# Attention scores of two heads on separate row tiles of TensorE, with the next pair's scores ahead of the odd step's transposes

### What is the reference?

```python
# L0, L3: 16 heads of 64, no mask.  L2: 16 heads of 16, with a mask.
q = split_heads(layernorm(x) @ Wq + bq)
k = split_heads(context @ Wk + bk)
v = split_heads(context @ Wv + bv)
scores = einsum('bhqd,bhkd->bhqk', q, k) / sqrt(head_dim)   # L0: not scaled
scores = where(mask, -1e15, scores)                          # L2 only
attn = softmax(scores, axis=-1)
x = x + einsum('bhqk,bhkd->bhqd', attn, v).merged() @ Wo + bo
# a mixture of experts or a feed-forward follows each attention
```

### What was edited?

The scores of two heads are made by `pair_scores`: for each half of the keys, the matmuls of the two heads alternate, each on its own 64 (L0, L3) or 32 (L2) rows of TensorE, into the two score buffers. L0 and L3 have three products (high with high, low with high, high with low), L2 two. Queries and keys need no copy on other rows, so the DMA copies and the zeroing of Q are gone, and the subtractions on GpSimd cover 128 rows at once. At odd steps TensorE waits until both score buffers are free, makes the scores of the next two steps and then the transposes of this step; VectorE and ScalarE copy the transposed blocks of an odd step out ahead of the fills' results. The small transposes of the reciprocal sums use the transpose form.

```diff
@@ -352,8 +352,8 @@
 
 
 
-                    Q = sb(nm + "_Q", [P, B, nh, TB], F32R, own)
-                    K = sb(nm + "_K", [P, B, 1 if att.twice else nh, 2, SK], F32R, own)
+                    Q = sb(nm + "_Q", [P, B, 1 if att.twice else 2, TB], F32R, own)
+                    K = sb(nm + "_K", [P, B, 2, SK], F32R, own)
                     q_raw = sb(nm + "_q_raw", [P, TB], F32, own)
                     k_raw = sb(nm + "_k_raw", [P, SK], F32, own)
                     if att.twice:
...
@@ -442,27 +436,13 @@
                         for b in range(B):
                             sp.dma_start(mraw[:, b * TTB:(b + 1) * TTB, :],
                                          a[nm + "_mask"][b].rearrange("(j p) s -> p j s", p=P)).then_inc(mask_loaded, 16)
-                    def copy_rows(b, n_split):
-
-                        sp.wait_ge(qk_split, n_split(1))
-                        for h in range(nh):
-                            sp.dma_start(Q[other_rows[h], b, h, :].bitcast(F32), q_low[own_rows[h], :].bitcast(F32)).then_inc(qk_copied, 16)
-                        for n in range(SK // N):
-                            sp.wait_ge(qk_split, n_split(n + 2))
-                            for h in range(nh):
-                                part = K[:, b, h, :, n * N:(n + 1) * N].bitcast(F32)
-                                sp.dma_start(part[other_rows[h]], part[own_rows[h]]).then_inc(qk_copied, 16)
-
                     if att.packed and not att.twice:
 
                         sp.wait_ge(w_split, 1)
                         load_wqk(sp, 1)
-                        copy_rows(0, lambda i: i)
 
                         def phase(ph, b):
                             kind = ph[0]
-                            if kind != "last":
-                                copy_rows(1 - b, lambda i: count(ph, 3, 3 + i))
                             if kind == "mid" and ph[2] == 2:
...
@@ -581,17 +560,26 @@
 
                     def scores(ph, s, b):
 
-                        t, h = s // nh, s % nh
                         for n in range(SK // N):
-                            for part in range(2 if att.packed else 0):
-                                last = nc.tensor.matmul(S[s % 2][n][:, :], Q[:, b, h, t * P:(t + 1) * P],
-                                                        K[:, b, 0 if att.twice else h, part, n * N:(n + 1) * N],
-                                                        start=(part == 0), stop=(part == 1))
-                            for c in range(0 if att.packed else ncc):
-                                lhs = Q[:, b, c if ncc > 1 else h, t * P:(t + 1) * P]
-                                last = nc.tensor.matmul(S[s % 2][n][:, :], lhs, K[:, b, c, n * N:(n + 1) * N],
+                            for c in range(ncc):
+                                last = nc.tensor.matmul(S[s % 2][n][:, :], Q[:, b, c, s * P:(s + 1) * P],
+                                                        K[:, b, c, n * N:(n + 1) * N],
                                                         start=(c == 0), stop=(c == ncc - 1))
                         last.then_inc(scores_ready, 1)
+
+                    def pair_scores(s, b):
+
+                        t = s // nh
+                        products = [(0, 0), (0, 1)] if att.twice else [(0, 0), (1, 0), (0, 1)]
+                        for n in range(SK // N):
+                            for m, (i, j) in enumerate(products):
+                                for two in range(2):
+                                    r = own_rows[(s + two) % nh]
+                                    last = nc.tensor.matmul(S[two][n][:, :], Q[r, b, i, t * P:(t + 1) * P],
+                                                            K[r, b, j, n * N:(n + 1) * N],
+                                                            start=(m == 0), stop=(m == len(products) - 1))
+                                    if n == SK // N - 1 and m == len(products) - 1:
+                                        last.then_inc(scores_ready, 1)
 
                     def pv(ph, hf, b, part, parts):
 
...
@@ -634,19 +622,23 @@
                         kind = ph[0]
                         fl = att.fills(kind)
                         for s in range(steps):
-                            if s + 1 < steps:
+                            if att.packed:
+                                if s % 2:
+
+                                    pe.wait_ge(scores_free, count(ph, steps, s + 1))
+                                    if s + 1 < steps:
+                                        pair_scores(s + 1, b)
+                                    elif kind != "last":
+                                        pe.wait_ge(qk_split, count(ph, 3, 6))
+                                        pair_scores(0, 1 - b)
+                                    transposes(ph, s)
+                            elif s + 1 < steps:
                                 if not (kind == "first" and s == 0):
                                     pe.wait_ge(scores_free, count(ph, steps, s))
                                 scores(ph, s + 1, b)
                             elif kind != "last":
                                 pe.wait_ge(scores_free, count(ph, steps, s))
-
-                                if att.twice:
-                                    pe.wait_ge(qk_split, count(ph, 3, 6))
-                                elif att.packed:
-                                    pe.wait_ge(qk_copied, count(ph, copies, 2 * copies))
-                                else:
-                                    pe.wait_ge(fill_taken, fills_before(att, ph, att.index(kind, ("K", ncc - 1, 1)) + 1))
+                                pe.wait_ge(fill_taken, fills_before(att, ph, att.index(kind, ("K", ncc - 1, 1)) + 1))
                                 scores(ph, 0, 1 - b)
 
 
...
+
+                    if not att.packed:
                         pe.wait_ge(q_zeroed, 1)
                     for f in att.projections:
                         fill(None, f, None, 0)
                     pe.wait_ge(fill_taken, len(att.projections))
-                    if att.twice:
+                    if att.packed:
                         pe.wait_ge(qk_split, 3)
-                    elif att.packed:
...
@@ -748,6 +738,8 @@
                         kind = ph[0]
                         fl = att.fills(kind)
                         for s in range(steps):
+                            if att.packed and s % 2:
+                                evacuate(ph, s)
                             if s + 1 < steps:
                                 exps(ph, s + 1, s + 1)
                             elif kind != "last":
@@ -759,12 +751,16 @@
                                         if kind != "first":
                                             act.wait_ge(o_taken, count(ph, 2, 0 if f[0] == "R0" else -1))
                                     take(f, fills_before(att, ph, k + 1), 1 - b)
-                            hf, h, q = s // half, s % nh, s // nh % 2
-                            act.wait_ge(tr_ready, count(ph, 2 * steps, 2 * s + 1))
-                            if s % half == 0 and kind != "first":
-                                act.wait_ge(pv_ready, count(ph, 2, hf - 1))
-                            nc.scalar.copy(probT[:, hf, h, 0:4, q * P:(q + 1) * P],
-                                           TR[0][:, :].rearrange("p (k q) -> p k q", q=P)).then_inc(evac_act, 1)
+                            if not (att.packed and s % 2):
+                                evacuate(ph, s)
+
+                    def evacuate(ph, s):
+                        hf, h, q = s // half, s % nh, s // nh % 2
+                        act.wait_ge(tr_ready, count(ph, 2 * steps, 2 * s + 1))
+                        if s % half == 0 and ph[0] != "first":
+                            act.wait_ge(pv_ready, count(ph, 2, hf - 1))
+                        nc.scalar.copy(probT[:, hf, h, 0:4, q * P:(q + 1) * P],
+                                       TR[0][:, :].rearrange("p (k q) -> p k q", q=P)).then_inc(evac_act, 1)
 
                     def high_parts(dst, src, lo, hi):
                         for kt in range(KT):
...
@@ -865,8 +856,8 @@
                             nc.vector.tensor_copy(q_near[:], q_raw[:]).then_inc(near_ready, 1)
                             dve.wait_ge(near_ready, n_near)
                             last = nc.vector.tensor_scalar(q_off[:], q_near[:], low_row[:, 0:1], None, ALU.mult)
-                        for h, r in enumerate([] if att.twice else own_rows):
-                            last = nc.vector.tensor_copy(Q[r, b, h, :], q_raw[r, :])
+                        else:
+                            last = nc.vector.tensor_copy(Q[:, b, 0, :], q_raw[:])
                         last.then_inc(q_high, 1)
 
                     def take(f, n, b, ph=None):
@@ -931,6 +922,8 @@
                                 maxes(ph, s + 1, s + 1, b)
                             elif kind != "last":
                                 maxes(ph, 0, steps, 1 - b)
```

(92 more changed lines are left out.)

### Where does the old version spend its time?

How to read it: one execution, slowest core, us unless ns; L and a number is a source line. 1 busy time by engine, 2 the same in 40 slices (tenths; PEclk the granted TensorE clock), 3 DMA queues, 4 the chain that set the end, 5 groups by cost and what they waited for, 6 DMA issues and landing times. The chain is left out here.

```text
span 2639.0 us, 41083 instructions
## 1 busy us (share of the span) xinstructions
PE 2217.5 (84%) x14210; PEld 1697.2 (64%) x14211; DVE 1319.0 (50%) x2410; ACT 1027.8 (39%) x1808; POOL 469.8 (18%) x476
## 2 busy tenths in 40 slices
PE   4999999992983875899999744899999997688974
PEld 3777777762872554566666533677777775578964
DVE  5565655553223455576777532555565565431111
ACT  3555555541321122555555402455555553110100
POOL 2222222212002000221111011322222221300002
PEclk8999999995997987999999856899999998799987
DMA  5111121213124000000000022111111111312131
GB/s 183 47 49 47 47 49 49 49 29 122 67 70 147 0 3 27 8 1 10 2 7 2 1 80 86 47 49 48 48 48 48 44 45 48 133 41 84 70 133 62
DMA packets 82464, 140.34 MB, mean 53 GB/s; under 512 B 12458, under 2 KB 51378, under 8 KB 78898
## 3 DMA queue, kind: packets, MB, share of 16 engines
q1 hardware_dynamic: 78552, 128.92, 16.3%
q0 software_dynamic: 3840, 10.49, 1.2%
HBM read 77.90 MB, written 19.53 MB: 37 GB/s over the span
## 5 line engine op out<-in xcount | busy, mean ns | idle before, releaser
L945 DVE COPY L_probT<-psum 128x512 f32<-128x512 f32 x392 | 271.0, 691 | 379.1 <-PE psum L629 378.1
L587 PE MATMUL psum<-L_K,L_Q 128*128 128x512 f32 x1536 | 449.1, 414 | 3.6 <-DMA L_K<-L_K 2.1
L744 ACT ACTIVATE L_prob<-psum,L_negmax 128x1024 f32<-128x1024 f32 x256 | 285.4, 1115 | 424.7 <-DVE L_negmax L831 424.6
L629 PE MATMUL psum<-ident,L_prob 128*128 128x128 f32 x3136 | 423.0, 278 | 18.8 <-ACT L_probT L766 12.9
L629 PEld LDWEIGHTS psum<-ident,L_prob 128*128 128x128 f32 x3136 | 340.1, 141 | 151.1 <-issue 110.7
L605 PE MATMUL psum<-L_probT,L_V 128*64 128x256 f32 (+2 forms) x3200 | 387.1, 392 | 4.3 <-ACT L_probT L766 4.3
L831 DVE TENSOR_REDUCE L_negmax<-psum 128x1 f32<-128x1024 f32 x256 | 313.3, 1224 | 52.7 <-PE psum L587 43.9
L587 PEld LDWEIGHTS psum<-L_K,L_Q 128*128 128x128 f32 x1536 | 260.7, 190 | 37.6 <-issue 2.2
L605 PEld LDWEIGHTS psum<-L_probT,L_V 128*64 128x64 f32 (+2 forms) x3200 | 170.4, 130 | 164.2 <-issue 95.9
L766 ACT COPY L_probT<-psum 128x512 f32<-128x512 f32 x392 | 227.5, 580 | 47.9 <-PE psum L629 42.2
L991 POOL TENSOR_TENSOR L_K<-L_k_raw,L_K 64x512 fp32r<-64x512 f32 (+1 forms) x144 | 183.3, 1273 | 264.3 <-ACT L_K L722 259.2
(11 more groups left out here) (319 smaller groups left out, 2799.5 us busy)
## 6 DMA issues: line engine op xcount, KB each, us to landing
L_K<-L_K SPq DMA_DIRECT2D x128, 256.0 KB, 3.5
L3f_up_sb<-in_L3f_up SPq DMA_DIRECT2D x8, 1888.0 KB
L_Q<-L_q_low SPq DMA_DIRECT2D x64, 128.0 KB, 2.3
L0f_up_sb<-in_L0f_up SPq DMA_DIRECT2D x8, 1024.0 KB
L3f_down_sb<-in_L3f_down SPq DMA_DIRECT2D x8, 944.0 KB
L_wqkv<-in_L_wqkv SPq DMA_DIRECT2D x20, 256.0 KB, 3.2
L_mraw<-in_L_mask SPq DMA_DIRECT2D x2, 2048.0 KB, 10.3
by_slot<-zeros SPq DMA_DIRECT2D x1, 3072.0 KB, 17.7
```

The costliest lines, as they stand in the source:

```text
L587: last = nc.tensor.matmul(S[s % 2][n][:, :], Q[:, b, h, t * P:(t + 1) * P], K[:, b, 0 if att.twice else h, part, n * N:(n + 1) * N], start ...
L629: last = nc.tensor.transpose(TR[i][:, j * P:(j + 1) * P], prob[:, s % 2, kt * P:(kt + 1) * P], ident[:])
L744: nc.scalar.activation(prob[:, s % 2, :], SPAN[s % 2], ACT.Exp, bias=negmax[:, s:s + 1], accum_out=sums[:, s:s + 1]).then_inc(prob_ready, 1)
L945: nc.vector.tensor_copy(probT[:, hf, h, 4:8, q * P:(q + 1) * P], TR[1][:, :].rearrange("p (k q) -> p k q", q=P)).then_inc(evac_dve, 1)
```

### What were the times without the change?

| what | value |
|---|---|
| median of 3 runs | 2639.59 us (2636.71 to 2640.03) |
| span of the profiled execution | 2639.0 us |
| L0 attention, steady part, 47 to 590 us: TensorE matmul busy | 536.0 of 543 us, granted clock 1.00 |
| L2 attention, steady part, 1072 to 1486 us: VectorE, ScalarE busy | 300.3, 241.6 of 414 us |
| L3 attention, steady part, 1668 to 2206 us: VectorE, ScalarE busy | 322.6, 288.7 of 538 us |
| score matmuls (L587) | 1536, busy 449.1 us, 414 ns each |
| eight products with V on two column tiles (L3) | 1.08 us in all |
| eight products with V on four column tiles (L2) | 0.64 us in all |

### Did it help?

Run time went up by 0.99%.

The changed kernel takes 2666.43 us (median of 6 runs, 2659.17 to 2672.22) against 2642.18 us for the kernel before (6 runs, 2636.71 to 2647.27): the ratio is 1.0099, 95% interval 1.0075 to 1.0123, so it is slower by 1%. Its profiled execution spans 2665.7 us; the one of before spanned 2639.0.

What follows compares the result with a forecast made beforehand. TensorE was taken to bound all three attention stages; scores were to save 64 + 58 = 122 us, less waits of 26 (L0, L3) and 24 (L2), about 72 us: 2568 us, between 2520 and 2625.

Steps and rivals of the forecast that it cites:

- six slots instead of eight: L0 and L3 scores: twelve overlapping 64-row matmuls take 1.4 us a pair of steps instead of 1.9, 64 us in all.
- four slots instead of eight: L2 scores: eight overlapping 32-row matmuls take 1.0 us a pair of steps, 0.9 us less, 58 us in all.
- What the new loop costs in L0 and L3: L0 and L3: waiting for both score buffers before a pair's scores shows about 0.8 us per four-pair phase, 26 us.
- the loop through the score buffers: L3: scores, two maxima, VectorE's evacuation, exponential and hand-over take 6.4 us, under TensorE's average 7.9 us a pair.
- nearly half of the gain goes, 34 us remain: L2: of the 58 us saved on scores, 24 us were expected to go to the score-buffer loop.
- The loop through VectorE that I had priced at 5.2 us: L2: score-buffer loop without the exponential, maximum with negation 1.5 us; 5.2 us and takes against TensorE's 5.4 us load.
- The strongest way to a slower kernel: L0 and L3: row-tiled matmuls or weight loads run serially, 0.96 us more in each of 128 pairs, near 2760 us; slower 0.13.
- the 64 that were forecast: L0 and L3: us saved on scores by six slots a pair of steps, 0.5 us less each.

### Why was the prediction wrong?

The forecast was 2568 us, faster by 2.7%; the kernel took 2666.4 us and became slower by 1.0%. **The main cause of the slowdown is the new order in L0 and L3: with the odd step's transposes and the next scores moved ahead of the product with V, nothing covers VectorE's normalisation (0.42 us and the hand-overs around it) before the output projection that needs it. TensorE waits 0.71 us twice a phase in the two stages, 45 us in all (an estimate: 64 places; the trace has 40.4 us of it on record). Taking this wait away alone, by exchanging output projections with other projections in the table of fills, brought the changed kernel from 2666.4 to 2623.0 us, 0.9942 of the kernel before (interval 0.9921 to 0.9963).** The same exchange in the kernel before changed nothing that can be measured (1.0016, interval 0.9999 to 1.0033).

Point by point:

- *TensorE bounds L0 and L3, and two heads' matmuls on different rows overlap, so a pair of steps needs six slots instead of eight: 0.5 us less.* Right. The two matmuls of a pair start 4 ns apart; twelve of them and the way to the next block take 1.59 us, where two steps' scores took 2.02: 0.43 us less a pair. The page "TensorE: Matmul & The Clock Gate" of the Trainium skill, section "Why this matters for your kernels", says that small-K matmuls, sliced by 32 partitions onto distinct row groups, run concurrently; the trace agrees, for L2's slices of 32 rows and for the 64-row halves of L0 and L3.
- *In L2 four slots instead of eight: 0.9 us less a pair.* Right for the work: TensorE's busy time in L2 fell by 42.6 us.
- *What the new loop costs in L0 and L3 is the wait for both score buffers, about 0.8 us a phase, 26 us in all.* This is the step that failed: the wait for the normalised product was put at nothing. I followed only the loop through the score buffers, and its wait hardly shows: TensorE waited 0.7 us in all for an exponential ahead of L3's scores. What came in its place was the 0.71 us for the normalised product, twice a phase. I did not ask which other waits the moved blocks had been covering. The trace of the kernel before could have told: there the output projection starts 2.9 us after the last product with V, with the normalisation in between, and of those 2.9 us the change moves 1.9 elsewhere (the odd step's transposes and the next scores). With the order alone, on full-array scores, the kernel took 2707.7 us (1.0262 of before, interval 1.0222 to 1.0302), with the wait for the normalised product in the same places; with row tiles and shorter transposes of the reciprocal sums in the old order it took 2634.1 us (0.9977, interval 0.9955 to 0.9999).
- *A change of kind between matmuls (full array to row tiles and back) was priced at nothing.* Too low. Row-tiled scores start 1.02 us after the start of eight transposes, full-array scores 0.85 us in either order, and both kinds of kernel with the new order wait for the same buffers there. That is 0.17 us on the way in. On the way out: a score matmul's slot is 0.23 us, as eight take 2.10 us and four 1.17; a pair's row-tiled block is 0.21 us longer than six slots (1.59 - 1.38), a block of eight full-array matmuls only 0.10 us longer than its slots (1.94 - 1.84). Together 0.28 us a pair, or 36 us over the 128 pairs of L0 and L3 (an estimate from these medians). The page "TensorEngine Tiling (Array Packing)" of the Trainium skill, section "Tiling Modes", says that changing the tiling mode drains TensorE; the 0.17 and 0.11 us agree with it, but no run here takes the change of mode alone.
- *A wait that was not seen at all: after the transposed reciprocal sums.* Before, transposes followed them; after, a key projection into the same PSUM bank follows one of the two and waits 0.46 us for ScalarE to copy the sums out, 6.5 us in all in L3 by the waits of the trace. A gain that was not seen either makes up for it: in the transpose form the sums take two instructions instead of four, 0.28 us less each time. Together this path took 34.0 us in L0 and L3 instead of 32.8.
- *L2: nearly half of the gain goes, 34 us remain.* Too good. L2 went from 411.8 to 400.8 us, and to 407.6 in the profile of the kernel with exchanged fills, whose L2 code is the same: 4 to 11 us remain. TensorE's idle time there rose by 31.6 us. The loop through VectorE that I had priced at 5.2 us was not what ended the waits: the transposes waited for ScalarE's copies and exponentials, 32.3 us in L2 after the change against 11.3 before. The row-tiled scores are too short to cover an exponential, the read of its sum and a copy (1.15 + 0.19 + 0.56 us): transposes could follow them after 1.12 us, and in the median followed after 1.63. The granted clock has a smaller part: in the changed kernel it was at the 1.2 GHz level for 13.7 us of L2, in the kernel before at no time there, which costs at most 7 us (an estimate, half of that time). All this is read from the trace and was not isolated by a run.
- *The strongest way to a slower kernel: row tiles that run one after the other, 2760 us.* The direction came, by another way; the matmuls overlapped.

Added up by the two traces, in L0 and L3 from the start of each block to the start of the next: the score blocks took 60 us less (208.5 instead of 268.7), near the 64 that were forecast. The products with V took 44 us more (291.2 instead of 247.6), through the output projection's wait behind them; the transposes 32 more (242.9 instead of 210.5), mostly through the later start of row- or column-tiled matmuls behind them; all other blocks together 19 more. Over the three stages TensorE's busy time fell by 62 us and its idle time rose by 87, and the kernel's span rose by 27.

### What carries over to other kernels?

When a block is moved forward on the engine that bounds the kernel, list what it leaves uncovered: at the place where it stood, two blocks now meet, and if the second needs what a slower engine makes of the first, that hand-over (0.71 us here) appears in full. It is cheap to repair, by putting independent work there, and a busy engine's "no idle time" in the profile before does not mean that no dependency is close. And a saving in busy time arrives only as far as no wait takes its place: here 62 us of TensorE's busy time were saved, and the kernel as a whole gained nothing until the order of the fills was adapted. When several things change at once, price each: here the smallest of them, a shorter form of a few transposes, gave 16 us of 2640 that would else be put down to the row tiles.

### What did the runs show of the hardware?

- Twelve fp32r matmuls of 64 rows by 512 columns, alternating between two row halves of the array, take 1.67 us with the last one's drain, the two of a pair starting 4 ns apart; four of 128 rows take 1.17 us and eight 2.10 us. Their twelve weight loads did not hold them up (1.24 us in all).
- Going from full-array transposes to row-tiled matmuls costs 0.17 us more than going to full-array matmuls, and 0.11 us more on the way back (an estimate from the medians of L3). The step from transposes to the column-tiled product with V shows the same 0.17 us: 1.02 us against 0.85 us to a full-array projection, in the changed kernel.
- The change dropped 42 MB of DMA traffic (140.34 to 98.53 MB) and a third of GpSimd's busy time (469.8 to 316.8 us). No run isolates this, but little can have come of it: in the kernel before, TensorE's scores had waited for those copies only 2.1 us in all.
- In L2 the granted clock fell from 2.4 to 1.2 GHz for 6.9 and 6.8 us after waits of TensorE of 1.94 and 4.02 us; eight transposes took 1.97 us there instead of 1.09.
